# Post-norm decoder layer on eight cores: pair 0's last residual moves from TensorE to VectorE, and the order ahead of and inside the first image's tiles is rewritten

## Chip, cores and metric

The kernel runs on all 8 cores of one Trainium2 chip, each with its own 4 of 32 sequences and no traffic between cores. The metric is device microseconds of the slowest core. Times of the runs are medians; a profiled execution has a span (first to last instruction of a core) that is a little shorter than its time.

## What is computed

Per sequence of 56 tokens and 128 channels, in this order: causal self-attention (16 heads of 8, 4 key groups), layer norm, cross-attention to 1500 context rows of 96 channels (8 heads of 64), layer norm, a mixture of 8 experts with the 2 best per token plus a shared expert (hidden size 256), layer norm.

```python
x = layernorm(x + self_attn(x))
q = x @ Wq; k = ctx @ Wk; v = ctx @ Wv          # 8 heads
x = layernorm(x + softmax(q k^T / 8) v @ Wo + bo)
s = softmax(x @ gate_w); best two, renormalized
y = sum_e w_e * ((silu(x @ w_gate[e]) * (x @ w_up[e])) @ w_down[e])
x = layernorm(x + y + shared expert)
```

## The kernel before

A core works on its 4 sequences (images, n = 0 to 3) in two pairs (p = 0, 1) of 112 tokens. One list, `schedule()`, holds items such as `("max", 0, 5)`. Each engine walks the same list and does its own part of those items that it has a function for, so the list is the order on every engine, and on SP's queue of loads too. Most products are made in three from a high and a low half of each operand (hi x hi, lo x hi, hi x lo); the high half is a rounding copy on ScalarE, the low half a subtraction: on GpSimd for context, values and weights ("ct", "v", "w"), on VectorE for queries and probabilities ("xq_lo", "lo").

Ahead of the tiles (the prologue):
- "masks" make the identity and the causal masks in bf16; S0k, S0q, S1 (maxima of scores), S2, S3 (scores, exponent on ScalarE), S4 (sums with values, eight products), O (four transposes, then the division on VectorE), S5, S6 (output product with the residual `x_rows`, made on GpSimd in item "O"), "stats1", "x1" and S7 are self-attention and the first norm of a pair. Pair 1's run is laid between the work of pair 0 and of image 0.
- "prod_qk" and "prod_vo" multiply weight pairs of cross-attention, one head an item; "qk_out" and "vo_out" copy four heads out.
- S8 makes the folded queries of a pair in parts (`Q_PARTS`: which heads a part has), ScalarE copies the high half, "xq_lo" (L1022) subtracts the low one.
- "max" (n, k): a product of 112 queries by 500 context rows (L677) and its maximum on VectorE (L1030); 12 per image in two banks, so product k waits for maximum k-2. After the twelfth VectorE makes `negm` (L1033), and "mrow" puts it as a row into the queries.
- "fill": warm-up products of bf16 zeros (L780).

Tiles: 12 "scores" items per image (three products each, L698 to L700), after every second one "exp" on ScalarE twice (high half and whole), "lo" (`p_lo`, L1038) on VectorE, and "sums" (L713 to L715) some four tiles later. The maxima of image n+1 run between the tiles of image n; `first_pace` says how many maxima follow each tile of image 0. `lane` and `after` place pair 1's items, `weights` the weight splits among the tiles. Items that share side banks form a lane, and each waits for the one before.

Feed-forward part: 18 units (9 experts by 2 pairs). Unit j: "gu" (L731 to L733, gate and up), SiLU on ScalarE (L915), "hid" on VectorE (L1121, for the shared expert L1118), "turn" (transposes, L743), "split" (ScalarE high, VectorE low, L1126), "down" (L759 to L770). The sums of the first eight units of a pair stand in `y_banks`, two halves of 128 columns; the ninth goes to `last_bank`. In the kernel before the norm's input x_ln is added by an identity product in the first "down" (L768), and "early" reduces the two halves to `r_ln` (L1137), which another identity product (L763) adds in the last one. Then "out" (statistics, L994 and L996; GpSimd's power, L1171) and "put" (L1000). Between units 7 and 9 VectorE also works the "gate" of pair 1 (L1093 to L1108).

Of the kernel before, what the change touches and what calls it, by code (L numbers as in the profile page):

```python
# [18 lines left out]
PT = 2 * T  # L19
# [34 lines left out]
Q_PARTS = (((0, 2), (2, 4), (4, 8)), ((0, 4), (4, 8)))  # L54
# [7 lines left out]
def schedule():  # L62
# [12 lines left out]
    def groups(name, p, *gs):  # L75
# [4 lines left out]
    add(("masks", 0), ("fill", 8, 0), ("S0k", 0), ("k_low", 0), ("S0q", 0), ("q_low", 0, 0), ("q_low", 0, 1),  # L80
        ("v_self", 0), ("masks", 1), ("S0k", 1), ("S0q", 1), ("S1", 0, 0), ("S1", 0, 1), ("S1", 0, 2), ("S1", 0, 3),
# [33 lines left out]
    weights = {(0, 3): 2, (0, 10): 3, (1, 1): 4, (1, 10): 5, (2, 1): 6, (2, 6): 7, (2, 10): 8}  # L115
    for n in range(B):
        for t in range(STEPS):
# [23 lines left out]
            if (n, t) == (0, 2):  # L141
                add(("ct", 1, 2))
# [1149 lines left out]
```

## Time and profile before

| | us |
|---|---|
| median of 3 runs (lowest, highest) | 152.18 (152.09, 152.33) |
| the profiled execution | 151.45 |
| its span, slowest core (all cores) | 149.7 (147.4 to 149.7) |
| busy in the span: TensorE, VectorE, ScalarE, GpSimd | 136.3, 106.6, 91.5, 69.2 |

A busy TensorE is one with a product under way, also where it runs at half clock; an engine's idle time matters only where the next work on the longest chain waits for it. The rows further down are of the profiled execution, of core 0 where no other is named.

### The profile page before, as it was taken

The page shows a single profiled execution, that of the slowest core. Times are in us where ns is not written, and L with a number is a line of the kernel's source. Part 1 is how long each engine was busy: PE and PEld are TensorE (multiplying, and loading weights), DVE is VectorE, ACT ScalarE, POOL GpSimd, SP SyncE. Part 2 cuts the span into 40 slices and gives each one's busy share as a digit, 9 for nine tenths or more (in the row PEclk, how much of TensorE's full clock was granted, in tenths as well). Part 3 has the DMA queues.
Part 4 walks back from the last instruction along what each step waited for, and adds up shares of the span by engine and source line. Part 5 has one row for each costly group of instructions (what it writes and reads, how often), then busy time and mean ns, then how long its engine had stood idle before and what let it go on. Part 6 is the DMA issues. An engine that isn't in the chain of part 4 may idle for free.

```text
span 149.7 us, 2235 instructions; the slowest of 8 cores (147.4 to 149.7 us)
## 1 busy us (share of the span) xinstructions
PE 136.3 (91%) x748; PEld 106.4 (71%) x749; DVE 106.6 (71%) x218; ACT 91.5 (61%) x165; POOL 69.2 (46%) x68
## 2 busy tenths in 40 slices
PE   6998989999976999999999999989999989789970
PEld 2864667446755888888888888878878778578860
DVE  0787566879699686878988885875685986936542
ACT  3554425971892898887998879565785235313520
POOL 8826320797197399738998477130400014001001
PEclk9999999999999999999999999999999999959998
DMA  4899941035623110750006400000000000000000
GB/s 123 176 255 161 196 162 49 2 105 145 202 75 105 51 48 32 202 186 3 0 30 186 149 4 0 0 0 0 0 0 4 0 2 2 0 0 9 11 0 15
DMA packets 4675, 10.07 MB, mean 67 GB/s; under 512 B 660, under 2 KB 2884, under 8 KB 4664
## 3 DMA queue, kind: packets, MB, share of 16 engines
q1 hardware_dynamic: 4520, 9.78, 24.9%
q10 hardware_dynamic: 144, 0.15, 0.5%
q8 instruction: 6, 0.10, 0.3%
q14 instruction: 5, 0.04, 0.1%
HBM read 9.81 MB, written 0.11 MB: 66 GB/s over the span
## 4 chain that ended last, share of the span: by engine, by line
PE 65%; DVE 20%; issue 9%; ACT 3%; POOLq 0%; POOL 0%; DVEq 0%; ACTq 0%
PE ps_u L713 7%; PE ps_a L677 6%; PE ps_u L715 6%; PE ps_u L714 6%; PE ps_b L698 5%; PE ps_b L699 5%; PE ps_b L700 5%; DVE mx L1030 4%; DVE p_lo L1038 3%; PE ps_a L780 2%; DVE m_pl L976 2%; DVE r_ln L1055 2%; PE ps_b L665 2%; PE ps_a L731 2%; PE ps_a L733 1%
## 5 line engine op out<-in xcount | busy, mean ns | idle before, releaser
L1030 DVE TENSOR_REDUCE mx<-ps_a 112x1 f32<-112x500 f32 x48 | 31.9, 674 | 10.8 <-PE ps_a L677 10.6
L1038 DVE TENSOR_TENSOR p_lo<-p_whole,p_hi 125x896 fp32r<-125x896 f32 x24 | 30.4, 1267 | 2.6 <-ACT p_whole L902 2.6
L900 ACT ACTIVATE p_hi<-ps_b 125x896 fp32r<-125x896 f32 x24 | 22.1, 921 | 15.9 <-PE ps_b L700 15.6
L1192 POOL TENSOR_TENSOR ct_lo<-ct_raw,ct_hi 96x500 fp32r<-96x500 f32 x12 | 19.8, 1653 | 11.5 <-ACT ct_hi L796 11.5
L1171 POOL TENSOR_TENSOR rstd<-mv,nhalf 112x1 f32<-112x1 f32 x6 | 4.9, 817 | 39.2 <-DVE mv L996 39.2
L902 ACT ACTIVATE p_whole<-ps_b 125x896 f32<-125x896 f32 x24 | 21.9, 914 | 0.0
L1198 POOL TENSOR_TENSOR v_lo<-v_raw,v_hi 125x384 fp32r<-125x384 f32 x12 | 14.4, 1202 | 16.1 <-ACT v_hi L796 15.9
L677 PE MATMUL ps_a<-ct_hi,xq_hi 96*112 96x500 f32 x48 | 20.0, 421 | 1.7 <-DVE mx L1030 1.7
L713 PE MATMUL ps_u<-p_hi,v_hi 125*97 125x448 f32 x48 | 18.3, 381 | 1.6 <-DVE p_lo L1038 1.2
L698 PE MATMUL ps_b<-xq_hi,ct_hi 97*125 97x448 f32 x48 | 17.6, 368 | 0.0
L699 PE MATMUL ps_b<-xq_lo,ct_hi 96*125 96x448 f32 x48 | 17.6, 367 | 0.0
L700 PE MATMUL ps_b<-xq_hi,ct_lo 96*125 96x448 f32 x48 | 17.6, 366 | 0.0
L714 PE MATMUL ps_u<-p_lo,v_hi 125*97 125x448 f32 x48 | 17.6, 366 | 0.0
L715 PE MATMUL ps_u<-p_hi,v_lo 125*96 125x448 f32 x48 | 17.6, 366 | 0.0
L915 ACT ACTIVATE p_s<-ps_a 112x256 f32<-112x256 f32 x18 | 6.9, 385 | 16.1 <-PE ps_a L733 16.0
L1121 DVE SCALAR_TENSOR_TENSOR ct_raw<-ps_a,wt,p_s 112x256 f32<-112x256 f32 x16 | 7.7, 482 | 8.1 <-ACT p_s L915 7.7
L677 PEld LDWEIGHTS ps_a<-ct_hi,xq_hi 96*112 96x112 f32 x48 | 8.4, 174 | 5.9 <-issue 4.4
L1204 POOL TENSOR_TENSOR gu_lo<-w_raw,gu_hi 128x768 fp32r<-128x768 f32 x6 | 11.7, 1952 | 0.9 <-ACT gu_hi L796 0.9
L713 PEld LDWEIGHTS ps_u<-p_hi,v_hi 125*97 125x97 f32 x48 | 7.8, 162 | 3.8 <-DVE p_lo L1038 1.9
L698 PEld LDWEIGHTS ps_b<-xq_hi,ct_hi 97*125 97x125 f32 x48 | 8.9, 186 | 1.8
L766 PE MATMUL ps_b<-wd_hl,v_hi 128*112 128x256 f32 x32 | 9.8, 352 | 0.0
L699 PEld LDWEIGHTS ps_b<-xq_lo,ct_hi 96*125 96x125 f32 x48 | 9.0, 188 | 1.0
(241 smaller groups left out, 292.6 us busy)
## 6 DMA issues: line engine op xcount, KB each, us to landing
w_raw<-in_w_all SPq DMA_DIRECT2D x9, 384.0 KB, 7.1
ct_raw<-in_ctx_t SPq DMA_DIRECT2D x12, 187.5 KB, 7.0
v_raw<-in_ctx_n SPq DMA_DIRECT2D x4, 562.5 KB
p_whole<-in_x_wqk SPq DMA_DIRECT2D x1, 448.0 KB, 7.2
p_whole<-in_x_wvo SPq DMA_DIRECT2D x1, 448.0 KB, 9.3
cst<-in_consts SPq DMA_DIRECT2D x1, 180.0 KB, 3.3
sw<-in_s_w ACTq DMA_DIRECT2D x1, 147.5 KB, 3.1
xt<-in_x_t SPq DMA_DIRECT2D x1, 112.0 KB, 3.4
```

Source lines behind the costliest of these rows:

```text
L677: mm(ps_a[k % 2][0:PT, 0:CHUNK], xq_hi[0:CX, n, r * PT:(r + 1) * PT], ct_hi[0:CX, s, chunk * CHUNK:(chunk + 1) * CHUNK], start=True, stop= ...
L698: mm(dst, ct_hi[:, s, keys], xq_hi[:, n, :], start=True, stop=False)
L699: mm(dst, ct_hi[0:CX, s, keys], xq_lo[:, n, :], start=False, stop=False)
L700: ins = mm(dst, ct_lo[:, s, keys], xq_hi[0:CX, n, :], start=False, stop=True)
L713: mm(ps_u[0:CX + 1, 0:XR], v_hi[0:KT, s, t, :], hi, start=(t == 0), stop=False, skip_group_check=True)
L714: mm(ps_u[0:CX + 1, 0:XR], v_hi[0:KT, s, t, :], lo, start=False, stop=False, skip_group_check=True)
L715: ins = mm(ps_u[0:CX, 0:XR], v_lo[0:KT, s, t, :], hi, start=False, stop=(t == NT - 1), skip_group_check=True)
L900: act_f(p_hi[use % 3][0:KT, :, :], src, ACT.Exp, scale=X_SCALE)
L902: act_f(p_raw[use % 2][0:KT, :, :], src, ACT.Exp, scale=X_SCALE).then_inc(exp_raw, 1)
L1030: reduce(mx[:, r, chunk:chunk + 1], ps_a[k % 2][0:PT, 0:CHUNK], AX.X, ALU.max).then_inc(a_max, 1)
L1038: tt(p_lo[use % 3][0:KT, :, :], p_raw[use % 2][0:KT, :, :], bits(p_hi[use % 3][0:KT, :, :]), ALU.subtract).then_inc(plo_set, 1)
L1192: ptt(ct_lo[:, s, cols], ct_raw[0:CX, c, :], bits(ct_hi[0:CX, s, cols]), ALU.subtract)\
```

## The change

- Pair 0's x_ln is no longer added by an identity product in the first "down", nor its reduced sum in the last. "early" for pair 0 is two additions on VectorE (first half of the bank + x_ln, then second half), "out" adds `last_bank` before the statistics, and both read and write `r_ln[0]`. Pair 1 stays as it was. Its last unit waits for the third of these additions instead of for "put".
- `Q_PARTS` of pair 0 has four parts of two heads instead of 2, 2 and 4 heads.
- The small items between image 0's maxima are dealt out anew, mostly one short product row behind each; S4 of pair 1 stands behind "mrow", O of pair 1 behind the first tile; six of the eight fills there go.
- "w" 1 stands right ahead of the tiles, "w" 2 moves from tile 3 to tile 7 and "w" 3 from tile 10 to tile 11 of image 0; "ct" (1, 2) moves from tile 2 to ahead of the tiles, "v" (0, 0) ahead of the first maximum. Two maxima of image 1 instead of three stand ahead of the tiles.
- The bf16 identity and first mask are made on ScalarE instead of VectorE.

```diff
-Q_PARTS = (((0, 2), (2, 4), (4, 8)), ((0, 4), (4, 8)))
+Q_PARTS = (((0, 2), (2, 4), (4, 6), (6, 8)), ((0, 4), (4, 8)))
...
-        ("S2", 1), ("S7", 0), ("prod_vo", 0), ("S8", 0, 0), ("S8", 0, 1), ("max", 0, 0), ("S3", 1, 0), ("max", 0, 1),
-        ("xq_lo", 0, 0), ("prod_vo", 1), ("prod_vo", 2), ("prod_vo", 3), ("vo_out", 0))
-
-    between = {2: [("S8", 0, 2), ("S3", 1, 1), ("xq_lo", 0, 1), ("v", 0, 0)], 3: [("w", 0)], 4: [("S3", 1, 2), ("v", 0, 1)],
-               5: [("S3", 1, 3)],
-               6: [("prod_vo", 4), ("prod_vo", 5), ("v", 0, 2)],
-               7: [("S4", 1, 0), ("S4", 1, 1), ("S4", 1, 2), ("S4", 1, 3)],
-               8: [("ct", 1, 0), ("prod_vo", 6), ("prod_vo", 7), ("vo_out", 1)], 9: [("w", 1), ("fill", 2, 1)],
-               10: [("ct", 1, 1), ("fill", 2, 1)], 11: [("xq_lo", 0, 2), ("fill", 1, 1)]}
+        ("prod_vo", 0), ("S2", 1), ("S7", 0), ("prod_vo", 1), ("S8", 0, 0), ("S8", 0, 1), ("v", 0, 0), ("max", 0, 0),
+        ("S3", 1, 0), ("max", 0, 1), ("xq_lo", 0, 0), ("prod_vo", 2))
+
+    between = {2: [("S8", 0, 2), ("xq_lo", 0, 1)], 3: [("S3", 1, 1)], 4: [("prod_vo", 3), ("vo_out", 0), ("w", 0)],
+               5: [("S8", 0, 3), ("xq_lo", 0, 2)], 6: [("S3", 1, 2), ("v", 0, 1)], 7: [("S3", 1, 3), ("xq_lo", 0, 3)],
+               8: [("prod_vo", 4), ("prod_vo", 5), ("v", 0, 2)], 9: [("prod_vo", 6), ("ct", 1, 0)],
+               10: [("prod_vo", 7), ("vo_out", 1), ("ct", 1, 1)], 11: [("fill", 1, 1)]}
     for k in range(2, MAXES):
         add(("max", 0, k), *between.get(k, ()))
-    add(("max", 1, 0), ("fill", 2, 1), ("max", 1, 1), ("mrow", 0), ("O", 1), ("fill", 1, 1), ("max", 1, 2))
-    first_pace = (2, 1, 1, 1, 1, 1, 1, 1, 0, 1, 1, 1)
-    maxes = [(n, k) for n in range(1, B) for k in range(MAXES)][3:]
+    add(("max", 1, 0), ("fill", 1, 1), ("mrow", 0))
+    groups("S4", 1, 0, 1, 2, 3)
+    add(("max", 1, 1), ("w", 1), ("ct", 1, 2))
+    first_pace = (1, 1, 1, 1, 1, 1, 2, 1, 1, 1, 1, 1)
+    maxes = [(n, k) for n in range(1, B) for k in range(MAXES)][2:]
     lane = {(n, 10): [("mrow", n + 1)] for n in range(B - 1)}
-    lane |= {(0, 1): [("S5", 1)], (0, 3): [("S6", 1), ("stats1", 1)], (0, 6): [("S7", 1)],
+    lane |= {(0, 0): [("O", 1)], (0, 2): [("S5", 1)], (0, 3): [("S6", 1), ("stats1", 1)], (0, 6): [("S7", 1)],
...
-    weights = {(0, 3): 2, (0, 10): 3, (1, 1): 4, (1, 10): 5, (2, 1): 6, (2, 6): 7, (2, 10): 8}
+    weights = {(0, 7): 2, (0, 11): 3, (1, 1): 4, (1, 10): 5, (2, 1): 6, (2, 6): 7, (2, 10): 8}
...
-            if (n, t) == (0, 2):
-                add(("ct", 1, 2))
...
                 if j == 2 * UNITS - 1:
-                    pe.wait_ge(out_set, 1)
+                    pe.wait_ge(r_set, 3)
...
-                        if half:
-                            pe.wait_ge(r_set, p + 1)
+                        if half and p:
+                            pe.wait_ge(r_set, 4)
                             mm(last_bank, ident[0:PT, 0:PT], r_ln[p][:, :], start=False, stop=False, skip_group_check=True)
...
-                        if first:
+                        if first and p:
                             mm(dst[:, 0:C], ident[0:PT, 0:PT], x_ln[p][:, :], start=False, stop=False,
                                skip_group_check=True)
...
                 dve.wait_ge(down_done, UNITS * (p + 1))
-                statistics(norm(item), p, last_bank)
+                if p == 0:
+                    tt(r_ln[0][:, :], last_bank, r_ln[0][:, :], ALU.add).then_inc(r_set, 1)
+                    dve.wait_ge(r_set, 3)
+                statistics(norm(item), p, last_bank if p else r_ln[0][:, :])
...
-                reduce(r_ln[p][:, :], y_banks[p].rearrange("p (k c) -> p c k", k=2), AX.X, ALU.add).then_inc(r_set, 1)
+                if p:
+                    reduce(r_ln[1][:, :], y_banks[1].rearrange("p (k c) -> p c k", k=2), AX.X, ALU.add).then_inc(r_set, 1)
+                    return
+                for half, other in ((0, x_ln[0]), (1, r_ln[0])):
+                    tt(r_ln[0][:, :], y_banks[0][:, half * C:(half + 1) * C], other[:, :], ALU.add).then_inc(r_set, 1)
+                    dve.wait_ge(r_set, half + 1)
```

## Rows read from the trace of the kernel before

**Rows 1.** The page, granted clock of TensorE in 40 slices of 3.74 us.
```profile
PEclk9999999999999999999999999999999999959998
```

**Rows 2.** Spans of the cores: from first to last instruction, mean granted clock.
```profile
core 0: 149.7 us, clock 0.985
...
core 4: 148.5 us, clock 0.996
```

**Rows 3.** Stretches of core 0: length, busy us by engine (instructions), granted clock, DMA share, GB/s.
```profile
4.00:8.00 4.00, 4.00 (x30) 3.56 (x28) 3.04 (x6) 2.42 (x10) 2.92 (x4) 1.00 0.85 180
...
39.00:43.50 4.50, 3.23 (x17) 2.27 (x16) 3.49 (x7) 4.50 (x8) 2.96 (x3) 1.00 0.42 123
43.50:47.30 3.80, 2.63 (x13) 1.94 (x13) 3.80 (x4) 2.09 (x5) 3.32 (x4) 1.00 0.34 99
...
60.00:75.00 15.00, 15.00 (x77) 12.56 (x76) 12.76 (x18) 13.19 (x20) 11.20 (x7) 1.00 0.32 97
```

**Rows 4.** Timeline of core 0, 22.5 to 39 us: start, length, instruction, idle before.
```profile
23.05 1.31 DVE L1030 TENSOR_REDUCE mx<-ps_a 112x1 f32<-112x500 f32 x2 [1.56 <-PE ps_a L677]
...
24.27 0.38 DVE L1022 TENSOR_TENSOR xq_lo<-ps_u,xq_hi 96x224 fp32r<-96x224 f32 x1
...
29.39 0.96 PE L561 MATMUL ps_b<-p_s,v_s 112*32 112x448 f32 x8
...
30.80 0.68 DVE L1030 TENSOR_REDUCE mx<-ps_a 112x1 f32<-112x500 f32 x1 [0.78 <-PE ps_a L677]
...
33.89 0.17 DVE L1033 TENSOR_REDUCE negm<-mx 112x4 fp32r<-112x12 f32 x1
...
34.80 0.54 ACT L796 ACTIVATE xq_hi<-side 1x448 fp32r<-1x448 f32 x1 [1.56 <-PE side L621]
...
35.60 0.38 PE L698 MATMUL ps_b<-xq_hi,ct_hi 97*125 97x448 f32 x1
```

**Rows 5.** Timeline of core 0, 39 to 52 us.
```profile
40.54 1.26 POOL L1192 TENSOR_TENSOR ct_lo<-ct_raw,ct_hi 96x500 fp32r<-96x500 f32 x1 [4.03 <-ACT ct_hi L796]
...
41.95 0.85 ACT L796 ACTIVATE gu_hi<-w_raw 128x768 fp32r<-128x768 f32 x1
...
43.14 1.84 POOL L1204 TENSOR_TENSOR gu_lo<-w_raw,gu_hi 128x768 fp32r<-128x768 f32 x1
...
43.48 0.46 PE L677 MATMUL ps_a<-ct_hi,xq_hi 96*112 96x500 f32 x1 [1.08 <-DVE mx L1030]
...
44.16 3.06 DVE L1038 TENSOR_TENSOR p_lo<-p_whole,p_hi 125x896 fp32r<-125x896 f32 x1
...
47.28 0.44 PE L713 MATMUL ps_u<-p_hi,v_hi 125*97 125x448 f32 x1 [1.17 <-DVE p_lo L1038]
...
48.33 1.08 DVE L1038 TENSOR_TENSOR p_lo<-p_whole,p_hi 125x896 fp32r<-125x896 f32 x1
```

**Rows 6.** Timeline of core 0, 126 to 150 us, the feed-forward part.
```profile
130.27 0.48 DVE L1121 SCALAR_TENSOR_TENSOR ct_raw<-ps_a,wt,p_s 112x256 f32<-112x256 f32 x1
...
130.97 0.41 DVE L1137 TENSOR_REDUCE r_ln<-ps_b 112x128 f32<-112x256 f32 x1
...
131.44 0.59 PE L763 MATMUL ps_u<-r_ln,cst 112*112 112x128 f32 x2 [1.60 <-DVE r_ln L1137]
...
134.66 0.29 DVE L994 BATCH_NORM_STATS2 st<-ps_u 112x6 f32<-112x128 f32 x1
...
137.63 0.49 DVE L1121 SCALAR_TENSOR_TENSOR ct_raw<-ps_a,wt,p_s 112x256 f32<-112x256 f32 x1 [0.24 <-ACT p_s L915]
...
138.98 0.48 DVE L1121 SCALAR_TENSOR_TENSOR ct_raw<-ps_a,wt,p_s 112x256 f32<-112x256 f32 x1 [0.57 <-ACT p_s L915]
```

**Rows 7.** Timeline of core 4, the same two products.
```profile
130.73 0.48 DVE L1121 SCALAR_TENSOR_TENSOR ct_raw<-ps_a,wt,p_s 112x256 f32<-112x256 f32 x1
...
136.49 0.48 DVE L1121 SCALAR_TENSOR_TENSOR ct_raw<-ps_a,wt,p_s 112x256 f32<-112x256 f32 x1 [0.22 <-ACT p_s L915]
```

**Rows 8.** Groups by line and form, 105 to 150 us: busy, mean ns, idle before.
```profile
L1055 DVE SCALAR_TENSOR_TENSOR r_ln<-ps_u,ry,r_ln 112x128 f32<-112x128 f32 x3 | 1.1, 351 | 0.1
```

More of the change, by code:

```diff
@@ L76, in groups @@
         add(*((name, p, g) for g in gs))
-    add(("masks", 0), ("fill", 8, 0), ("S0k", 0), ("k_low", 0), ("S0q", 0), ("q_low", 0, 0), ("q_low", 0, 1),
-        ("v_self", 0), ("masks", 1), ("S0k", 1), ("S0q", 1), ("S1", 0, 0), ("S1", 0, 1), ("S1", 0, 2), ("S1", 0, 3),
+    add(("masks", 0), ("fill", 8, 0), ("S0k", 0), ("k_low", 0), ("masks", 1), ("S0q", 0), ("q_low", 0, 0),
+        ("q_low", 0, 1), ("v_self", 0), ("masks", 2), ("S0k", 1), ("S0q", 1), ("S1", 0, 0), ("S1", 0, 1), ("S1", 0, 2), ("S1", 0, 3),
         ("T", 0, 0), ("fill", 1, 3), ("T", 0, 1), ("fill", 1, 3), ("T", 0, 2), ("ct", 0, 0), ("S2", 0), ("k_low", 1),
@@ L887, in masks @@
             def masks(item, m):
-                if m:
+                if m == 0:
                     act.wait_ge(cst_ld, 16)
+                    copy(ident_b[:, :], ident[:, 0:PT]).then_inc(masks_set, 1)
+                elif m == 1:
+                    copy(mask_b[:, 0, :, :], over(cst[0:PT, None, 128:128 + PT], [PT, SJ, PT])).then_inc(masks_set, 1)
+                else:
                     copy(mask_b[:, 1, :, :], over(cst[0:PT, None, 128 + PT:128 + 2 * PT], [PT, SJ, PT]))\
@@ L945, in free @@
                 return lane_free[turn(item)[0]]
-            def masks(item, m):
-                if m == 0:
-                    dve.wait_ge(cst_ld, 16)
-                    cp(ident_b[:, :], ident[:, 0:PT]).then_inc(masks_set, 1)
-                    cp(mask_b[:, 0, :, :], over(cst[0:PT, None, 128:128 + PT], [PT, SJ, PT])).then_inc(masks_set, 1)
             def q_low(item, p, part):
@@ L1131, in last @@
                 dve.wait_ge(down_done, UNITS * (p + 1))
-                statistics(norm(item), p, last_bank)
+                if p == 0:
+                    tt(r_ln[0][:, :], last_bank, r_ln[0][:, :], ALU.add).then_inc(r_set, 1)
+                    dve.wait_ge(r_set, 3)
+                statistics(norm(item), p, last_bank if p else r_ln[0][:, :])
             def early(item, p):
                 dve.wait_ge(down_done, UNITS * (p + 1) - 1)
-                reduce(r_ln[p][:, :], y_banks[p].rearrange("p (k c) -> p c k", k=2), AX.X, ALU.add).then_inc(r_set, 1)
+                if p:
[4 more added lines that the diff above has]
+                    dve.wait_ge(r_set, half + 1)
             def put(item, p):
-                normalized(norm(("out", p)), p, xn[:, p, :], last_bank, out_set)
-            stages = {"masks": masks, "q_low": q_low, "k_low": k_low, "v_self": v_self, "S1": S1, "S2": S2, "O": O, "stats1": stats1, "x1": x1,
+                normalized(norm(("out", p)), p, xn[:, p, :], last_bank if p else r_ln[0][:, :], out_set)
+            stages = {"q_low": q_low, "k_low": k_low, "v_self": v_self, "S1": S1, "S2": S2, "O": O, "stats1": stats1, "x1": x1,
                       "xq_lo": rest_of_queries, "max": maxima, "lo": probs_lo, "Y": Y, "stats2": stats2,
```

## The prediction

> **What bounds the kernel now.** I read the spans of the cores first: core 0 is the slowest with 149.7 us, and it sets the time, not an average; core 4 has 148.5 us [rows 2]. Then the granted clock in slices [rows 1]: it is at its upper level, 2.4 GHz, everywhere but in two slices near 131 to 139 us. The two cores differ there. Core 0 falls to half after its wait, core 4 doesn't, and between the same two products of the feed-forward part core 0 takes 130.27 to 137.63, 7.36 us [rows 6], core 4 takes 130.73 to 136.49, 5.76 us [rows 7]. So the fall costs core 0 1.6 us, and core 4, which is 148.5 us long although it does not fall, is the next bound.
>
> The table of stretches comes third [rows 3]. From 60 us on TensorE is full (15.00 of 15.00 us, 77 products, so 0.195 us each), and what another engine saves there is worth nothing. Between 39 and 47.3 it isn't full: 3.23 us busy of 4.50, then 2.63 of 3.80, while VectorE is busy 3.49 and 3.80. There VectorE is what TensorE waits for: 1.08 us for a maximum and 1.17 us for the low half of the probabilities [rows 5]. The first maxima show the converse [rows 4]. VectorE is done with them at 33.89, but twelve of 0.66 us (1.31 for two) and two splits of 0.38 are 8.7 us from 23.05, or 31.8. The missing 2 us are gaps like the 0.78 us before 30.80, where TensorE stood in the eight products of S4 (0.96 us) before it came to the next row. The last view is the feed-forward part: TensorE waits 1.60 us for the sum of pair 0's residual [rows 6], which stands on VectorE behind the whole gate of pair 1, one product and one split.
>
> **Feed-forward part.** Removed from TensorE: the identity product of the sum (two instructions) and that of x_ln, and with the first the wait. Added to VectorE: the reduction of 0.41 us becomes two additions, and a third comes before the statistics. No row shows an addition of this form. Above it is the reduction, 0.41; below it is free only if something else is waited for, and here VectorE is the full engine, so I bound it from below by the split of 96x224 at 0.38 less its overlap, 0.30. I take 0.37, near the 0.35 of a 112x128 pass with one operand in PSUM [rows 8]. The chain on VectorE, counted from product 10 at 130.27: product and split 0.70 (130.27 to 130.97), two additions 0.74, product 11 and split 0.70, third addition 0.37, statistics 0.55 (0.29 [rows 6], and their closing step about as long), product 12 and split 0.70, normalization 0.40 (again a pass of 112x128), so product 13 comes at 130.27 + 4.16 = 134.4. TensorE can follow: it comes free at 129.8, and three units of 1.35 (137.63 to 138.98) with x_ln's product of pair 1, 0.2, end at 134.1, which is in time. Before, product 13 was at 137.63. Core 0 gains 3.2 us, and by the same 4.16 from 130.73 core 4 gains 136.49 - 134.89 = 1.6 us. Nothing waits 1.6 us in this order any more (the largest gap is some 0.3 us, for product 10), so I expect no fall. At the end of pair 1 the wait of the last products is now for the third addition instead of the normalization, over 10 us done, and costs nothing.
>
> **First maxima.** TensorE now has one short item between two maxima: two heads of S8, one row of S3 or one or two small products, each some 0.2 to 0.45 us, beside the maximum's own 0.2. That fits in VectorE's 0.66. S4, three quarters of the fills (six of eight) and O leave the row. VectorE has two splits more of half the size before the last maximum (2 x 0.38, the third of 0.61 after it goes), so it ends at 23.05 + 12 x 0.66 + 4 x 0.36 + 0.3 for the starts = 32.7, 1.2 us earlier than 33.89 [rows 4]. From there to the first score it was 1.71 us; O and a fill go out of this and S4 comes in, 0.96 us, which covers the copy of the row of maxima, 0.54, as they did. I leave it at 1.7, and the scores begin at 34.4 instead of 35.60.
>
> **First tiles.** Here part is given back. GpSimd now has the weight split (1.84), then the context split (1.26), and only then the residual of pair 1 (by columns 128/500 of 1.26, 0.32; with a start I take 0.45) [rows 5]. ScalarE comes to the first after S4: 32.7 + 0.2, the row's product 0.4, S4 0.96, then its copy, 0.54 as that of the row [rows 4], and the high half, 0.85 [rows 5], make 35.7. So the residual is ready at 35.8 + 3.55 = 39.4, and S6 waits for it. TensorE comes there after fifteen products of 0.195 (four tiles of three, three maxima) and the five of O and S5 (0.12 each as in S4, with a start each some 0.2): 34.4 + 2.9 + 1.0 = 38.3 or 38.4. A new wait of 1.0 us. Queued behind it are the tiles 4 and 5, and on VectorE the statistics, the first low half and all that follows. Then from 40.0: statistics 0.5, low half 1.08, maximum 0.66, x1 0.4, maximum 0.66, second low half 1.08 (the weight split that held it for 3.06 us at 44.16 is now three tiles later [rows 5]), maximum 0.66. That is 45.0, and with its product the second pair of sums starts at 45.4 against 47.28. Two maxima less stand before it; one of them is made up behind it on TensorE (0.2). That is 1.7 us. The third low half can meet GpSimd's splits of v and context: nothing if it comes first, 1.0 if last; I take 0.2. The head gains 1.5 us. Its bounds: 0.3, if the new wait is 1.7 and the third low half loses its 1.0 on a path where TensorE has no slack yet; 2.7, if the residual is early, for then the scores' 1.2 and the waits of 1.08 and 1.17 all but vanish. The ends are as likely, so I stay in the middle.
>
> What the row at 44.16 shows is a subtraction of 1.08 us that lasts 3.06 while GpSimd is in its split of 1.84, begun at 43.14, and in others behind it. The Trainium skill (SBUF — State Buffer, SBUF: two separate sides) has it that a VectorE instruction with two SBUF inputs and a GpSimd one take a port pair in turn, the later one blocked whole. The trace agrees with that here. By it, what is moved off the second low half falls on a later one, and the head would gain nearer to 0.5 than to 1.5 if that one is waited for too.
>
> **Masks.** They go from VectorE (3.04 us busy from 4 to 8 us) to ScalarE (2.42), while TensorE is full, 4.00 of 4.00 [rows 3]; what is saved or lost there lies beside it. Loads: the queue of SP passes a weight piece behind two context pieces, and those land long before their use. I cost both at 0; without the cover a context piece landing late would stop the maxima of its chunk.
>
> **Sum.** Core 0: 149.7 - 3.2 - 1.5 = 145.0. Core 4: 148.5 - 1.6 - 1.5 = 145.4, now the slowest. The slowest core falls by 4.3 us. The profiled execution, 151.45, would be 147.15; the median of the runs, 152.18, lies 0.7 above it and gives 147.9. I say 148.0.
>
> **Rivals.** (a) Both parts work: 148.0, chance 0.50, by itself 147.0 to 148.8. (b) The feed-forward part works and the head gives nothing, as the residual and the third low half take it back. For it: GpSimd's queue of 3.55 us; against: 1.08 and 1.17 us of wait whose cause is moved. 148.0 + 1.5 = 149.5, chance 0.25. (c) The clock falls somewhere else, at half for one such stretch, 1.6 us: 149.6, or 150.2 if the head is late too. For it: the six fills that go, and the new wait; against: waits of 1.08 and 1.17 us were followed by no fall, one of 1.60 was, on core 0. Chance 0.12. A rule that speaks for (c) is in the Trainium skill (TensorE: Matmul & The Clock Gate, What's actually happening): the slow clock is the default, and only activity lifts it; with fills taken out, by that alone, the head would lose what (c) says. (d) The change doesn't do what it says: VectorE is so full between units 10 and 13 that TensorE waits as long, in smaller pieces, and the head comes to nothing; 151.9 to 152.4, chance 0.05. (e) Slower, by one mechanism: S6's wait. If GpSimd's two splits are blocked by VectorE as VectorE was at 44.16 (2 us each), the wait becomes 5 us instead of 1, the clock falls (1.6), and it ends at 148.0 + 4.0 + 1.6 = 153.6. It decides from a wait of about 3.8 us on. Against it: VectorE's instructions at that time are maxima, which kept 0.68 us beside GpSimd. Chance 0.08.
>
> **Range and chances.** A measurement of this kernel tells 0.2%, 0.3 us, from no change. From 146.9 to 150.0 lie (a), (b) and over half of (c): 0.82. Faster: (a), (b), (c) and a part of (d), 0.88; within 0.2%: 0.04; slower: 0.08.
>
> **What would show it.** No wait of TensorE over 0.5 us between units 8 and 13 and a full clock there on all cores; product 13 some 4.2 us after product 10. Last maximum of image 0 near 32.7, first score at 34.4, S6 waiting 1 us for GpSimd's residual, second low half at 1.1 us, second sums at 45.4. All cores within 2 us, with core 4 the longest. It is wrong if S6 waits over 2 us, if the clock row shows a 5 before 60 us, or if an addition on VectorE costs over 0.5 us.

## The result and the profile after

| | us |
|---|---|
| before, in the same session (4 runs) | 152.2 (152.09 to 152.33) |
| after, median of 4 runs | 146.88 (146.41 to 147.11) |
| ratio | 0.9659, interval 0.9629 to 0.9689 |
| the profiled execution after | 146.74 |
| its span, slowest core (all cores) | 145.0 (143.7 to 145.0) |

The kernel is 5.3 us faster. The ratio is the comparison of the runs with its interval, 0.9659; the two medians alone give 0.965. The forecast was 148.0, with a range of 146.9 to 150.0. The median is 1.1 us under the forecast and 0.02 us under the lower end of the range, in the middle of runs from 146.41 to 147.11; the ratio, applied to the 152.18 of before, gives 147.0. So it stands at the edge of the range. Some "highest" values further down, 157 to 163 us, are executions in which cores of one die had a lower mean clock, down to 0.80 to 0.88; no ratio contains them. Here are the clock in 40 slices, the row that answers to [rows 1], and three spans, which answer to [rows 2].

```profile
span 145.0 us, 2222 instructions; the slowest of 8 cores (143.7 to 145.0 us)
...
PEclk9999999999999999999999999999999999999996
```

```profile
core 0: 144.5 us, clock 0.994
...
core 4: 144.1 us, clock 0.989
...
core 6: 145.0 us, clock 0.991
```

The fall of the clock near 131 us is gone on all cores (products 10 to 13 take 4.26 to 4.32 us on each), and the cores lie within 1.3 us. The slowest is core 6. In the profile before, the cores 0, 2, 5 and 6 had fallen.

Next the feed-forward part of core 0, which answers to [rows 6]: start, length, instruction, idle before.

```profile
128.25 0.48 DVE L1117 SCALAR_TENSOR_TENSOR ct_raw<-ps_a,wt,p_s 112x256 f32<-112x256 f32 x1
...
128.95 0.28 DVE L1140 TENSOR_TENSOR r_ln<-ps_b,x_ln 112x128 f32<-112x128 f32 x1
129.26 0.29 DVE L1140 TENSOR_TENSOR r_ln<-ps_b,r_ln 112x128 f32<-112x128 f32 x1
...
129.59 0.48 DVE L1117 SCALAR_TENSOR_TENSOR ct_raw<-ps_a,wt,p_s 112x256 f32<-112x256 f32 x1
...
130.29 0.28 DVE L1129 TENSOR_TENSOR r_ln<-ps_u,r_ln 112x128 f32<-112x128 f32 x1
...
130.60 0.29 DVE L990 BATCH_NORM_STATS2 st<-r_ln 112x6 f32<-112x128 f32 x1
...
132.51 0.48 DVE L1117 SCALAR_TENSOR_TENSOR ct_raw<-ps_a,wt,p_s 112x256 f32<-112x256 f32 x1 [0.28 <-ACT p_s L917]
```

Product 10 is at 128.25 and product 13 at 132.51: 4.26 us, where it was 7.36 on this core and 5.76 on core 4 [rows 6, 7]. The wait of 1.60 us is not there any more. From the first addition to the second are 0.31 us.

The head on core 6, the slowest. It answers to [rows 4] and [rows 5]; its first maximum begins at 23.38 against 23.05 there, so 0.33 comes off when the two are compared.

```profile
23.38 1.31 DVE L1026 TENSOR_REDUCE mx<-ps_a 112x1 f32<-112x500 f32 x2 [1.56 <-PE ps_a L675]
...
32.85 0.17 DVE L1029 TENSOR_REDUCE negm<-mx 112x4 fp32r<-112x12 f32 x1
...
34.83 0.37 PE L696 MATMUL ps_b<-xq_hi,ct_hi 97*125 97x448 f32 x1
...
36.00 1.84 POOL L1208 TENSOR_TENSOR gu_lo<-w_raw,gu_hi 128x768 fp32r<-128x768 f32 x1 [1.48 <-ACT gu_hi L794]
...
37.80 1.25 POOL L1196 TENSOR_TENSOR ct_lo<-ct_raw,ct_hi 96x500 fp32r<-96x500 f32 x1
...
39.02 0.45 POOL L1181 TENSOR_TENSOR x_rows<-xn,bias 112x128 f32<-112x128 f32 x1
...
39.61 0.44 PE L586 MATMUL side<-x_rows,cst 112*112 112x128 f32 x2 [0.92 <-POOL x_rows L1181]
...
42.54 0.45 PE L675 MATMUL ps_a<-ct_hi,xq_hi 96*112 96x500 f32 x1 [0.59 <-DVE mx L1026]
...
42.79 1.82 POOL L1191 TENSOR_TENSOR x_rows<-x_ln,bias 112x128 f32<-112x128 f32 x1 [0.57 <-DVE x_ln L996]
...
43.21 1.08 DVE L1034 TENSOR_TENSOR p_lo<-p_whole,p_hi 125x896 fp32r<-125x896 f32 x1
...
45.31 0.37 PE L711 MATMUL ps_u<-p_hi,v_hi 125*97 125x448 f32 x1
```

The steps of the head can be read off one below the other: the row of maxima, the first score, GpSimd's queue of weight split, context split and residual, S6 waiting 0.92 us for the last of them, the second low half at its undisturbed 1.08 us (3.06 in [rows 5]), and the second pair of sums. GpSimd has begun a residual 0.42 us before that low half, but here it is GpSimd's instruction that is lengthened, to 1.82 us. The table of stretches of the same core, to set beside [rows 3]:

```profile
4.00:8.00 4.00, 4.00 (x28) 3.70 (x26) 1.67 (x4) 3.12 (x11) 2.72 (x4) 1.00 0.82 163
39.00:43.50 4.50, 3.30 (x17) 2.66 (x18) 3.16 (x7) 2.96 (x4) 2.48 (x4) 1.00 0.55 164
43.50:50.00 6.50, 6.50 (x37) 5.46 (x36) 4.97 (x8) 4.64 (x10) 5.49 (x4) 1.00 0.08 13
```

TensorE is still not full from 39 to 43.5 (S6's wait and one of 0.59), but from 43.5 on it is, where it had 2.63 of 3.80 before. From 4 to 8 us VectorE is down from 3.04 to 1.67 us and ScalarE up from 2.42 to 3.12, as the move of the masks lets expect; TensorE is full there as before.

All further comparisons go by stages, since the moment at which the first maximum product starts differs from core to core and run to run (21.7 to 22.9 us after, 21.9 to 23.0 before), whatever the kernel, and would hide tenths. Each entry is the middle of the eight cores, read from their timelines. They agree within 0.3 us save where two values stand, where a core is named, and for core 2 of xln_both, which has 88.57 from M to F. M is the start of the first maximum product, F that of the first product of the feed-forward part on VectorE.

| kernel | M to first score | M to second sums | M to F | products 10 to 13 |
|---|---|---|---|---|
| before | 13.07 | 24.74 | 90.1 | 7.35 on four cores, 5.77 on four |
| after | 11.97 | 22.46 | 88.13 | 4.28 |

M to F gains 1.97 us, the feed-forward part 3.07 on a core that had fallen and 1.49 on one that had not. The other stages behind M are the same (F to product 9: 15.70 and 15.70; product 13 to the end: 12.0 and 12.03).

### The profile page after: what moved, and what is told of

Read it like the earlier page. It is cut to its first block, busy times and chain, and to the rows that moved or that the text cites. A ratio compares the mean times of both kernels' runs of the same rounds, so it can differ in the third digit from the quotient of the medians.

```text
span 145.0 us, 2222 instructions; the slowest of 8 cores (143.7 to 145.0 us)
## 1 busy us (share of the span) xinstructions
PE 133.6 (92%) x739; PEld 104.1 (72%) x739; DVE 105.1 (72%) x219; ACT 92.3 (64%) x168; POOL 71.4 (49%) x68
## 4 chain that ended last, share of the span: by engine, by line
PE 68%; DVE 15%; issue 9%; ACT 3%; POOL 3%; POOLq 0%; DVEq 0%; ACTq 0%
PE ps_a L675 8%; PE ps_u L711 7%; PE ps_u L713 7%; PE ps_u L712 7%; PE ps_b L696 6%; PE ps_b L697 6%; PE ps_b L698 6%; PE ps_a L778 2%; DVE m_pl L972 2%; PE ps_b L663 2%; DVE r_ln L1051 2%; DVE ct_raw L1117 2%; PE side L609 1%; POOL gu_lo L1208 1%; PE ps_a L729 1%
## 5 line engine op out<-in xcount | busy, mean ns | idle before, releaser
L1196 POOL TENSOR_TENSOR ct_lo<-ct_raw,ct_hi 96x500 fp32r<-96x500 f32 x12 | 20.6, 1724 | 7.6 <-ACT ct_hi L794 7.6
L904 ACT ACTIVATE p_whole<-ps_b 125x896 f32<-125x896 f32 x24 | 21.9, 912 | 0.0
L1202 POOL TENSOR_TENSOR v_lo<-v_raw,v_hi 125x384 fp32r<-125x384 f32 x12 | 13.7, 1143 | 8.4 <-ACT v_hi L794 8.4
L1208 POOL TENSOR_TENSOR gu_lo<-w_raw,gu_hi 128x768 fp32r<-128x768 f32 x6 | 12.8, 2136 | 6.4 <-ACT gu_hi L794 6.3
L698 PEld LDWEIGHTS ps_b<-xq_hi,ct_lo 96*125 96x125 f32 x48 | 9.0, 188 | 0.9
```

The lines of the kernel that those rows point to most:

```text
L698: ins = mm(dst, ct_lo[:, s, keys], xq_hi[0:CX, n, :], start=False, stop=True)
L904: act_f(p_raw[use % 2][0:KT, :, :], src, ACT.Exp, scale=X_SCALE).then_inc(exp_raw, 1)
L1196: ptt(ct_lo[:, s, cols], ct_raw[0:CX, c, :], bits(ct_hi[0:CX, s, cols]), ALU.subtract)\
```

## The experiments

### Each half of the change alone, and the wait filled

`ffn_only` is the kernel before with the hunks of "down", "early" and "out"; `head_only` has all other hunks. `wait_filled` keeps the wait of the kernel before and lets TensorE work in it:

```diff
 # wait_filled, on the kernel before, in "down" of the last unit
 if half:
+    if p == 0:
+        freed(pe, ("logits", 1))
+        for _ in range(6):
+            mm(side_ps[0:PT, 0:SG * PT], ident_b[0:PT, :], mask_b[:, 0, :, :].rearrange("p j n -> p (j n)"), start=True, stop=True)
     pe.wait_ge(r_set, p + 1)
```

> The kernel before with the feed-forward part of the change alone. If the wait of 1.6 us and the fall of the clock behind it are both gone, the stretch from product 10 to product 13 takes 4.3 us on every core (7.4 and 5.8 before), the slowest core is 3.1 us shorter where it fell, and the median goes from 152.2 to 149.0 or 149.4. Rival: the head's gain is what shows in the whole and the additions only move the wait: then over 151. If the two parts help each other (a clock that stays up only with both), this run and the head alone sum to clearly less than 5.3 us.

> The changed kernel with pair 0's residual back on TensorE: the new order, parts and masks alone. The first score comes 12.0 us after the first maximum's product (13.1 before) and the second sums 22.5 us after it (24.8 before), so 2.0 us less: 150.2. The fall of the clock on some cores stays. Rival: the head gives nothing by itself (rival b of the prediction): 152.

> The kernel before with six bf16 products (448 columns, about 1.15 us together, into a bank that is read out by then) put into TensorE's wait for pair 0's reduced sum; the wait itself stays 1.6 us. If the idle wait is what lets the clock fall, no core falls, product 10 to 13 takes 5.8 us on all cores, and the median is 1.0 to 1.6 us under 152.2, with the rest of the feed-forward part's gain (1.5 us) still missing. Rival: the fall has another cause: half of the cores still show 7.4 us and the time stays at 152.2.

| kernel | us (lowest, highest) | ratio, interval | M to F | products 10 to 13 |
|---|---|---|---|---|
| ffn_only | 148.78 (148.53, 157.77) | 0.9775, 0.9749 to 0.9801 | 90.11 | 4.28 |
| head_only | 149.53 (148.36, 149.88) | 0.9795, 0.9758 to 0.9832 | 88.11 | 7.35 on two cores, 5.77 on six |
| wait_filled | 150.4 (150.12, 150.65) | 0.9877, 0.9855 to 0.9899 | 90.1 | 5.77 on all eight |

By the stages the work of the two halves adds up: each shows its own gain and nothing of the other's. Core 0 of head_only, where the wait stayed:

```profile
129.88 0.67 PE L761 MATMUL ps_u<-r_ln,cst 112*112 112x128 f32 x2 [1.60 <-DVE r_ln L1133]
...
132.47 0.48 DVE L1117 SCALAR_TENSOR_TENSOR ct_raw<-ps_a,wt,p_s 112x256 f32<-112x256 f32 x1 [2.65 <-ACT p_s L917]
```

and core 0 of wait_filled, with six products that nobody reads:

```profile
130.30 1.30 PE L765 MATMUL side<-mask_b,ident_b 112*112 112x448 bf16 x6
132.06 0.47 PE L768 MATMUL ps_u<-r_ln,cst 112*112 112x128 f32 x2 [0.46 <-DVE r_ln L1142]
...
133.79 0.48 DVE L1126 SCALAR_TENSOR_TENSOR ct_raw<-ps_a,wt,p_s 112x256 f32<-112x256 f32 x1 [1.78 <-ACT p_s L920]
```

The work goes on no earlier (5.77 us as on the cores that had not fallen), yet no core falls and the kernel gains 2 us. That shows that TensorE's idleness in the wait causes the fall, and not the late sum or what follows it; the fall costs 7.35 - 5.77 = 1.58 us of the stage. So of the feed-forward part's 3.07 us, 1.58 is clock and 1.49 is work.

The whole times of the halves, 3.6 and 2.8 us, make 6.4, more than the 5.3 of both. The work adds up, the clock does not. Count a core as fallen where its mean clock over an execution is 0.987 or less: no core of wait_filled has that, and none of ffn_only but in its execution of 157.77 us. The 40 executions of the kernel before that were measured beside the runs below, and enter the ratios, have 1 to 7 such cores, 5.0 in the mean. The six of head_only have 0, 0, 1, 1, 2 and 2; the two without one take 148.36 and 148.45 us, the others 149.43 to 149.88. So the new head by itself spares many cores the fall, in one third of its executions all of them, and its 2.8 us hold a part of the clock's price that ffn_only removes as well. Why the same wait of 1.60 us makes fewer cores fall there was not found out.

### What parts of the new head are worth

Three kernels take one part of the new head back each, the rest as in the kernel after. The other parts (`Q_PARTS`, the masks, the order of the loads and the two maxima) have no run of their own.

```diff
 # fills_back: four of the six fills behind the maxima 9 and 10, one more ahead of mrow, one behind it
-    9: [("prod_vo", 6), ("ct", 1, 0)],
-    10: [("prod_vo", 7), ("vo_out", 1), ("ct", 1, 1)],
+    9: [("prod_vo", 6), ("ct", 1, 0), ("fill", 2, 1)],
+    10: [("prod_vo", 7), ("vo_out", 1), ("ct", 1, 1), ("fill", 2, 1)],
-    add(("max", 1, 0), ("fill", 1, 1), ("mrow", 0))
+    add(("max", 1, 0), ("fill", 2, 1), ("mrow", 0))
-    add(("max", 1, 1), ("w", 1), ("ct", 1, 2))
+    add(("fill", 1, 1), ("max", 1, 1), ("w", 1), ("ct", 1, 2))
 # s4_row: S4 of pair 1 behind maximum 8 instead of behind mrow
-    8: [("prod_vo", 4), ("prod_vo", 5), ("v", 0, 2)],
+    8: [("S4", 1, 0), ("S4", 1, 1), ("S4", 1, 2), ("S4", 1, 3), ("prod_vo", 4), ("prod_vo", 5), ("v", 0, 2)],
-    groups("S4", 1, 0, 1, 2, 3)
 # w_back: weight splits 2 and 3 where they were
-    weights = {(0, 7): 2, (0, 11): 3,
+    weights = {(0, 3): 2, (0, 10): 3,
```

> The changed kernel with the six warm-up products back in their places. Theory: five of them stand ahead of the first score, where TensorE has 0.2 to 0.3 us left beside a maximum, and delay it by 0.4 to 0.9 us; no clock is saved by them, since none falls without them: 147.3 to 147.7. Rival: they lie in gaps and cost nothing, 146.9; or they hold up a clock and the time falls.

> The changed kernel with S4 of pair 1 back in the row of maxima (behind the ninth). Theory: its 0.96 us do not fit beside a maximum's 0.66, so VectorE stands still 0.5 us or more there, and behind the row the copy of the maxima (0.54 us) is no longer covered, while 0.9 us of TensorE's work goes from there: first score at 12.0 us behind the first maximum, within 0.3 either way, and the whole within 0.4 us of 146.9. Rival: the place of S4 is what the head's gain came from: first score 12.8 or more, 147.7.

> The changed kernel with weight splits 2 and 3 back behind tiles 3 and 10 of image 0. If moving split 2 out of the first tiles is what takes the second low half from 3.06 to 1.08 us, that subtraction takes 2.5 to 3.1 us again, the second sums come 1 to 2 us later than 22.5 us behind the first maximum, and the median is 0.8 to 1.8 us over 146.9. Rival: VectorE's order (two maxima fewer ahead) is what counts and the port was no bound: 146.9 within 0.3.

| kernel | us (lowest, highest) | ratio, interval | M to first score | M to second sums | M to F |
|---|---|---|---|---|---|
| fills_back | 147.91 (147.21, 148.41) | 0.9729, 0.9697 to 0.9762 | 12.82 | 23.19 | 88.84 |
| s4_row | 148.07 (147.62, 162.55) | 0.9721, 0.968 to 0.9762 | 12.95 | 23.17 | 88.84 |
| w_back | 147.67 (146.95, 148.08) | 0.9691, 0.9664 to 0.9718 | 11.98 | 23.15 | 88.68 |

M to F loses 0.71, 0.71 and 0.55 us. That the three make 1.97 is no proof that they are the whole gain: at the first score fills_back loses 0.85 and s4_row 0.98, together 1.83, where the new head gains only 1.10. The parts overlap, and s4_row puts S4 together with two products, which the kernel before did not. What is shown is that each of the three delays the kernel if it is taken back alone. In fills_back VectorE idles ahead of a maximum where the two fills stand (core 1):

```profile
31.52 0.68 DVE L1026 TENSOR_REDUCE mx<-ps_a 112x1 f32<-112x500 f32 x1 [0.47 <-PE ps_a L675]
```

In s4_row I had expected the whole to stay within 0.4 us of 146.9; that was wrong. Eight products in one go starve VectorE as they did in [rows 4], and longer, since the other items of that place still stand behind them (core 1):

```profile
32.46 2.27 DVE L1025 TENSOR_REDUCE mx<-ps_a 112x1 f32<-112x500 f32 x3 [1.67 <-PE ps_a L674]
```

On core 5 of the same run the clock fell too, at the head. One product of the scores there and one of the same form 3.7 us later:

```profile
35.02 0.57 PE L696 MATMUL ps_b<-xq_lo,ct_hi 96*125 96x448 f32 x1
...
38.68 0.37 PE L696 MATMUL ps_b<-xq_lo,ct_hi 96*125 96x448 f32 x1
```

That core had its second sums at 24.33 instead of 23.17, 1.16 us more, and F at 90.01. It is no single case: each of the three executions behind the ratio has one or two cores with a mean clock of 0.983. In w_back the second low half is the step that is disturbed again (core 0):

```profile
42.35 1.83 POOL L1208 TENSOR_TENSOR gu_lo<-w_raw,gu_hi 128x768 fp32r<-128x768 f32 x1
...
43.36 1.77 DVE L1034 TENSOR_TENSOR p_lo<-p_whole,p_hi 125x896 fp32r<-125x896 f32 x1
...
44.14 1.30 POOL L1191 TENSOR_TENSOR x_rows<-x_ln,bias 112x128 f32<-112x128 f32 x1
```

It ends at 45.13, which is 0.95 behind the end of GpSimd's split at 44.18; of its 1.08 us nearly all came after that, so it didn't go at half speed beside the split but stood. The 3.06 us of [rows 5] are the same thing over a series: the split begun at 43.14, a residual and a value split followed without a gap and ended at 46.29, and the low half ended 0.93 later. In w_back VectorE got in after one instruction and GpSimd's next one took 1.30 us (0.45 in the series of the kernel before); there the low half stood behind all three. Which of the two happens was not settled.

### GpSimd's queue ahead of S6

The change brought a wait of its own, 0.92 us. Three kernels move the weight splits to get rid of it. All take ("w", 1) out of its place ahead of the tiles.

```diff
-    add(("max", 1, 1), ("w", 1), ("ct", 1, 2))
+    add(("max", 1, 1), ("ct", 1, 2))
-    weights = {(0, 7): 2, (0, 11): 3, (1, 1): 4, (1, 10): 5, (2, 1): 6, (2, 6): 7, (2, 10): 8}
 # w1_late
+    weights = {(0, 4): 1, (0, 8): 2, (0, 11): 3, (1, 1): 4, (1, 10): 5, (2, 1): 6, (2, 6): 7, (2, 10): 8}
 # w1_six
+    weights = {(0, 6): 1, (0, 9): 2, (0, 11): 3, (1, 1): 4, (1, 10): 5, (2, 1): 6, (2, 6): 7, (2, 10): 8}
 # w_spread
+    weights = {(0, 6): 1, (0, 11): 2, (1, 3): 3, (1, 10): 4, (2, 1): 5, (2, 6): 6, (2, 10): 7, (3, 3): 8}
```

> The changed kernel with weight split 1 behind tile 4 of image 0 instead of ahead of the tiles (split 2 behind tile 8). GpSimd then makes pair 1's residual in time and S6's wait of 0.92 us goes. Theory: the split then stands at the second low half as split 2 did, and blocks it by 0.5 to 0.8 us, so that the second sums come 22.2 to 22.5 us behind the first maximum (22.5 in the changed kernel): 146.6 to 146.9. Rival: S6's wait is a loss like any other, and 0.9 us is gained: 146.0.

> The same with split 1 behind tile 6 and split 2 behind tile 9, past the second low half. Theory: S6's wait goes and the second low half keeps 1.08 us; the second sums come 21.6 to 21.8 us behind the first maximum, 0.7 to 0.9 us earlier, and so does the feed-forward part unless a later low half pays for it: 146.0 to 146.3. Rival: GpSimd is full from 46 us on, so each split moved back is paid there: 146.9.

> The changed kernel with the weight splits spread out: split 1 behind tile 6 of image 0, split 2 behind tile 11, the others one place later each and the last in image 3. Theory: S6's wait goes as with split 1 behind tile 6 (second sums 21.7 us behind the first maximum), and no low half is held for 4 us behind a series of GpSimd's splits, so the gain of 0.7 us lasts to the feed-forward part: 87.4 us from the first maximum to the first product there, against 88.1; median 146.1 to 146.4. Rival: a later low half pays all the same and it stays at 88.1 or more: 146.9.

| kernel | us (lowest, highest) | ratio, interval | M to second sums | M to F |
|---|---|---|---|---|
| w1_late | 146.89 (146.73, 147.1) | 0.9651, 0.9621 to 0.9682 | 22.44 | 88.1 |
| w1_six | 147.58 (147.41, 159.44) | 0.9715, 0.9675 to 0.9755 | 21.75 | 88.70 |
| w_spread | 147.72 (147.13, 159.59) | 0.9717, 0.9694 to 0.974 | 21.76 | 88.79 |

In all three the wait for the residual is gone, and none is faster. w1_late loses the same 0.7 us a few steps on: its second low half takes 1.76 us behind the split that now stands in tile 4. The other two are 0.7 us ahead at the second sums and 0.6 behind at F. On core 4 of w1_six a later low half meets a series of GpSimd:

```profile
51.81 1.27 POOL L1196 TENSOR_TENSOR ct_lo<-ct_raw,ct_hi 96x500 fp32r<-96x500 f32 x1
52.52 4.19 DVE L1034 TENSOR_TENSOR p_lo<-p_whole,p_hi 125x896 fp32r<-125x896 f32 x1
53.04 1.83 POOL L1208 TENSOR_TENSOR gu_lo<-w_raw,gu_hi 128x768 fp32r<-128x768 f32 x1
...
54.81 0.95 POOL L1202 TENSOR_TENSOR v_lo<-v_raw,v_hi 125x384 fp32r<-125x384 f32 x1
...
56.76 0.44 PE L711 MATMUL ps_u<-p_hi,v_hi 125*97 125x448 f32 x1 [0.73 <-DVE p_lo L1034]
```

Three instructions end at 55.76, the low half at 56.71, again 0.95 later. TensorE's wait of 0.73 us for it and one of 0.23 at 53.36 are 0.96 of the 1.3 us lost between the second sums and F; where the rest goes was not found. In w_spread the low halves of core 0 are nearly undisturbed (sum of the twelve up to 75 us 14.5 us, against 16.5 after for as many), but now ScalarE's high halves of the weights stand ahead of its copies of the sums, for which TensorE waits:

```profile
60.12 0.84 ACT L794 ACTIVATE gu_hi<-w_raw 128x768 fp32r<-128x768 f32 x1
60.86 0.54 ACT L794 ACTIVATE u_s<-ps_u 97x448 f32<-97x448 f32 x1
...
61.54 0.41 PE L711 MATMUL ps_u<-p_hi,v_hi 125*97 125x448 f32 x1 [0.56 <-ACT u_s L794]
...
97.14 0.84 ACT L794 ACTIVATE wd_hl<-w_raw 128x768 fp32r<-128x768 f32 x1
97.88 0.55 ACT L794 ACTIVATE u_s<-ps_u 97x448 f32<-97x448 f32 x1
...
98.56 0.41 PE L711 MATMUL ps_u<-p_hi,v_hi 125*97 125x448 f32 x1 [1.14 <-ACT u_s L794]
```

The two waits are 1.70 us where the kernel after has one of 0.4 in this stretch. That is the 1.3 us between being 0.7 ahead and 0.66 behind.

### The two fills that are left

```diff
 # fill_none
-    11: [("fill", 1, 1)]}
+    11: []}
-    add(("max", 1, 0), ("fill", 1, 1), ("mrow", 0))
+    add(("max", 1, 0), ("mrow", 0))
```

> The changed kernel without the two warm-up products that are left between the last maxima of image 0. Theory: they are in the way as the six others were, but behind the last maxima TensorE has to wait for VectorE anyway: first score at most 0.1 us earlier, 146.9. Rival: without them the clock falls at the head on some cores (as it did on one core with S4 back in the row), 1 us or more later there.

149.05 us (148.2 to 149.81), ratio 0.979, 0.9761 to 0.982: over 2 us worse than after. The clock in 40 slices of its slowest core, 5, and the stretches of core 0 (columns as in [rows 3]):

```profile
PEclk9999999995599999999999999999999999999997
```

```profile
30.00:32.00 2.00, 1.60 (x5) 0.64 (x5) 1.74 (x4) 1.10 (x2) 2.00 (x3) 1.00 0.62 175
32.00:34.00 2.00, 1.79 (x12) 0.93 (x12) 0.74 (x2) 0.54 (x1) 1.56 (x2) 0.53 0.30 91
34.00:38.00 4.00, 4.00 (x15) 2.86 (x12) 1.21 (x4) 1.78 (x3) 1.84 (x2) 0.50 0.60 183
```

All eight cores fall to half, 1.2 GHz, between 31.3 and 33.9 us, and each stays there for about 6.8 us. M to first score is 13.17 to 13.34, at least 1.2 more than after, and M to F 90.1 to 90.4. No long wait is ahead of it: the longest on core 0 is the 0.54 us for `negm`, and TensorE was busy 1.60 of 2.00 us in the stretch before. The last maximum comes no earlier, `negm` being at M + 10.0 with the two fills and without them. So six fills more, in fills_back, cost 0.7 us, and the last two less cost 2.2: all eight gone is 1.45 us worse than all eight kept. So the expectation failed, and its rival, which named the clock, was right. This is also the trace that bears on the rule behind rival (c). The Trainium skill (TensorE: Matmul & The Clock Gate, What's actually happening) has the slow clock as the default that only activity lifts. The trace agrees: without the two fills the granted clock is at half from about 32 us on core 0, with them it stays up.

### x_ln of pair 1 on VectorE

`spread_xln` is w_spread with the residual of pair 1 made like that of pair 0; `xln_both` is the kernel after with that alone.

```diff
-                            pe.wait_ge(r_set, 4)
+                            pe.wait_ge(r_set, 5)
...
-                        if first and p:
-                            mm(dst[:, 0:C], ident[0:PT, 0:PT], x_ln[p][:, :], start=False, stop=False,
-                               skip_group_check=True)
...
-                if p:
-                    reduce(r_ln[1][:, :], y_banks[1].rearrange("p (k c) -> p c k", k=2), AX.X, ALU.add).then_inc(r_set, 1)
-                    return
-                for half, other in ((0, x_ln[0]), (1, r_ln[0])):
-                    tt(r_ln[0][:, :], y_banks[0][:, half * C:(half + 1) * C], other[:, :], ALU.add).then_inc(r_set, 1)
-                    dve.wait_ge(r_set, half + 1)
+                for half, other in ((0, x_ln[p]), (1, r_ln[p])):
+                    tt(r_ln[p][:, :], y_banks[p][:, half * C:(half + 1) * C], other[:, :], ALU.add).then_inc(r_set, 1)
+                    dve.wait_ge(r_set, 3 * p + half + 1)
```

> The same, and pair 1's x_ln too is added on VectorE, so that no identity product is left in the first unit of either pair. Theory: TensorE is the full engine in pair 1's units and VectorE has time for one more addition there: product 10 to 13 takes 4.1 us or a little less instead of 4.28, and from 13 to the end it stays 12.0 us or grows by up to 0.1: 145.9 to 146.3. Rival: VectorE bounds units 10 to 12 (the chain of 4.2 us that the prediction counted), then 4.28 stays.

> The changed kernel, with one thing more: x_ln of pair 1 is added on VectorE as for pair 0, so TensorE drops the last identity product and VectorE has two additions of 0.3 us where it had one reduction of 0.4. The head is that of the changed kernel: first score 11.97 us after the first maximum product, second sums 22.46, first product of the feed-forward part 88.13. Theory: between products 10 and 13 the spread kernel with the same edit took 4.05 us instead of 4.28, since TensorE has one product of 0.2 us less there and TensorE, not VectorE, sets those units; so 4.05 us, the spans 0.2 us shorter, the end after product 13 0.1 us longer (12.13 against 12.03, the two additions), and the time 146.8 to 146.9, ratio to the kernel before 0.964 to 0.966, a difference that this measurement can just not tell from none. Rival: what the second addition costs is more than the product saves, 4.28 us again and 147.1.

| kernel | us (lowest, highest) | ratio, interval | M to F | products 10 to 13 | product 13 to end |
|---|---|---|---|---|---|
| spread_xln | 147.61 (147.29, 158.38) | 0.9705, 0.9686 to 0.9724 | 88.81 | 4.05 | 12.15 |
| xln_both | 146.83 (146.71, 147.28) | 0.9664, 0.9646 to 0.9681 | 88.13 | 4.06 | 12.14 |

Both show the same shift: 0.22 us less between the products, where a product of TensorE is gone, and 0.11 more at the end for the second addition. The 0.1 us that is left can't be told from none by the time, 146.83 against 146.88. Core 0 of xln_both:

```profile
128.48 0.48 DVE L1114 SCALAR_TENSOR_TENSOR ct_raw<-ps_a,wt,p_s 112x256 f32<-112x256 f32 x1
...
132.53 0.48 DVE L1114 SCALAR_TENSOR_TENSOR ct_raw<-ps_a,wt,p_s 112x256 f32<-112x256 f32 x1 [0.16 <-ACT p_s L914]
```

No kernel of this study beats the kernel after by more than the measurement can tell.

## Why the prediction was right, and where it was off

**What bounds the kernel.** Right: the fall on some cores, TensorE full from 60 us on, VectorE ahead of it at 39 to 47. M to F changed with the head alone (88.11 in head_only, 90.11 in ffn_only). One reading was off: the row of [rows 1] has one slice with a 5, 131.0 to 134.7 us, and its 8 is the last slice, at the kernel's end; so the fall lasts under 4 us, and not from 131 to 139.

**Feed-forward part.** Right in mechanism and nearly in size: product 13 was to come 4.16 us after product 10 and came 4.26 on core 0; the gain was to be 3.2 and 1.6 and was 3.07 and 1.49. The addition was priced at 0.37 and takes 0.31 from start to start. The stretch was not shortened by this: the prediction let VectorE's chain set product 13 and had TensorE "in time", but VectorE idles 0.28 us ahead of product 13, and without x_ln's product on TensorE the stretch is 4.05 us. So TensorE sets the pace there, and that 4.16 and 4.26 lie so near to one another is partly luck.

**First maxima.** `negm` was put at 32.7 and is at 32.85 - 0.33 = 32.5 by the clock of [rows 4]; the first score was put at 34.4 and is at 34.5. The second came out by two errors that cancel. From `negm` to the first score 1.7 us were left as before, in the belief that S4 would take the place of what went out; it is 1.98 (1.46 in s4_row, where S4 is not there). And the prediction named only S4 as a cause of VectorE's gaps, while fills_back has one of 0.47 us: the fills were the other.

**First tiles.** The residual was put at 39.4 and is ready at 39.47 on core 6 (39.1 after the shift); S6's wait was put at 1.0 and is 0.92; the second low half was put at 1.08 and takes it. The second sums were put at 45.4 and start at 45.31 - 0.33 = 45.0. The step that was mis-sized is the chain on VectorE ahead of that. From the statistics to the second low half it was summed from whole lengths, 0.5 + 1.08 + 0.66 + 0.4 + 0.66 = 3.3 us; on core 6 it is 40.31 to 43.21, 2.90, since the records of neighbours overlap by about 0.1 each. So M to the second sums gains 24.74 - 22.46 = 2.28 us, where 1.9 was forecast. Of the 0.4 that were to be given back for the maxima and a third low half, 0.3 were (1.97 left at F), though the third low half took its 1.08 (46.38 below). The head's term was 1.5 and measured 1.97, within its bounds of 0.3 and 2.7.

**Masks and loads.** They were put at 0. TensorE is full from 4 to 8 us in both kernels, and M lies at 22.4 us in the middle of the cores before and 22.25 after, with a scatter of over 1 us, so nothing speaks against it; it has no run of its own.

**The rule on the two sides of SBUF.** The prediction said that by it the disturbance would only move, and the head would gain nearer to 0.5 if a later low half were waited for too. The Trainium skill (SBUF — State Buffer, SBUF: two separate sides) says that a VectorE instruction with two SBUF inputs and a GpSimd one that reads SBUF exclude one another for the whole instruction. The trace agrees: every low half that took longer, in all runs, ends 0.93 to 0.97 us behind an instruction of GpSimd. The same page says that the one that starts first gets the ports; by the recorded starts it isn't so here. On core 6 of the kernel after the split that began first is the one that is lengthened, from 1.26 to 2.76 us, and it ends 1.11 us behind the low half:

```profile
45.81 2.76 POOL L1196 TENSOR_TENSOR ct_lo<-ct_raw,ct_hi 96x500 fp32r<-96x500 f32 x1 [0.30 <-ACT ct_hi L794]
46.38 1.08 DVE L1034 TENSOR_TENSOR p_lo<-p_whole,p_hi 125x896 fp32r<-125x896 f32 x1
```

The disturbance did move. The second low half lost 1.98 us, and yet the first twelve low halves of core 0 sum to 16.45 us after and to 16.70 before. It was not waited for where it went: cores of the kernel after whose twelve sum to 14.7 and to 16.5 need the same 88.1 us from M to F. In w_back they sum to 15.4, less than on core 0 of the kernel after, but w_back is slower, since there the one low half that TensorE waits for is among the disturbed.

**Sum.** The predicted span was 145.4, on core 4, after a fall of 4.3 us in the slowest core; it was 145.0, on core 6, a fall of 4.7. Core 4 as the next bound was a reading of one execution: which core is the slowest goes by the moment M, and this moves by over 1 us among cores and runs. The other 0.6 us of the miss is in the step from the profiled execution to the median. I took it over from before, 152.18 - 151.45 = 0.7; after it is 146.88 - 146.74 = 0.14. The offset was a draw: none of the 40 executions of the kernel before that were measured beside the experiments is below 151.45. So it could not be carried over. Together 0.4 + 0.6 and 0.1 of rounding are the 1.1 us between forecast and result.

**Rivals.** (a) happened, and its result lies 0.1 us under the range that (a) had by itself. (b), nothing from the head, is refuted by head_only's 1.99 us from M to F. (c), a fall elsewhere, didn't happen, but was near: it happens with two fills less on all cores, and on one or two cores with S4 in the row. Its price was put at 1.6 us; it is 2.2 in fill_none. Its second figure, 150.2, is no sum of the prediction's terms: the fall on top of (b) makes 149.5 + 1.6 = 151.1. (d) and (e) fell with the wait of S6 at 0.92 us and the gaps of the feed-forward part at 0.3.

## What to carry to other kernels

Count what VectorE waits for in a row of products that it consumes: a long item or fills between them can delay all that follows (0.7 us each here), but the last fills may hold the clock, so they are to be taken out one at a time with an eye on the granted clock. A subtraction on VectorE that the bottleneck waits for must not fall together with a series on GpSimd; moving such a series helps only if the instruction that it hits instead has slack. The time of a program on eight cores is its slowest core's, so halves of a change are compared by stages on each core and their whole times are not added. Nor do the losses of parts that are taken back one by one have to add up to the gain.

## What the runs showed of the hardware

- A low half of 1.08 us took 1.77, 3.06 and 4.19 us behind one, three and three instructions of GpSimd, and ended 0.93 to 0.95 us after the last of them in each case. While a series runs without a gap VectorE may not get in between its instructions.
- It goes the other way too: GpSimd's context split of 1.26 us took 2.76 us in the kernel after, begun at 45.81 with the low half of 46.38 beside it on core 6, and ended 1.11 us behind it. Which of the two is lengthened can't be told from which record begins first (GpSimd's records are rough).
- The clock falls without a long wait: in fill_none behind a stretch in which TensorE was busy 1.60 of 2.00 us, on all eight cores. In the kernel before, a single wait of 1.60 us made four of eight cores fall in the profiled execution, and two of eight in head_only with the same wait; over all executions it is 5.0 of eight in the mean and 0 to 2.
- Six products of 1.30 us in all inside that wait kept the clock up on all cores (0.46 us of waiting left) and were worth 2 us to a kernel that did more work and had its results no earlier.
